# A side bank for the pieces of the softmax bound, and rotary products two steps later

## The chip, the cores and the metric

One Trainium2 chip, all 8 cores. The batch has 8 sequences and each core computes one of them with the same program; nothing passes between cores. The metric is the device time of the slowest core in microseconds (us), median of the runs: 1134.27 us for the kernel before (3 runs, 1133.92 to 1138.67).

## What is computed

The reference, cut to what matters for one sequence of 2048 rows and 1024 columns (16 heads of 64):

```
xn = layernorm(x)
q, k, v = xn @ Wq, xn @ Wk, xn @ Wv            # split into 16 heads of 64
q, k = rope(q), rope(k)                        # t * cos + t_rot * sin
s = softmax(causal(q @ k.T / 8)) @ v @ Wo
h = layernorm(xn) * ln_gamma + ln_beta
y = silu(h @ dequant(fc1_q) + fc1_bias)        # 1024 -> 4096
z = y @ dequant(fc2_q) + fc2_bias              # 4096 -> 1024
out = x + s * silu(xn + 0.5 * z)
```

The weights fc1_q and fc2_q are integers with a scale per 128 rows.

## The kernel before, in words

The program is written for each engine by hand: Python builds one list of instructions per engine (PE is TensorE, VE is VectorE, SC is ScalarE, GP is GpSimd, called POOL in the profile, SP is SyncE, which issues most DMAs), and each engine runs its list in order. `wait` puts a wait on a semaphore into an engine's list, ahead of the next instruction of that engine (lines 57 to 64).

**Stages.** A prologue normalises x, transposes it to `xn` (features on partitions) and computes q, k and part of v for head pair 0. Then comes attention over 8 head pairs. Then fc1 with SiLU (L864, L875), whose result is spilled to DRAM, and fc2 with the output projection (L931, L906).

**Attention steps.** A pair's scores are computed in transposed form, key rows on partitions. For each pair `m` there are four groups of 512 queries (`qg`) with 4, 8, 12 and 16 key tiles of 128, taken two at a time: 2, 4, 6 and 8 steps, 20 per pair, 160 in all. A step issues the scores of two key tiles (L658) into the PSUM tensors ps[0] and ps[1], the exponentials (L679), then some fill work on TensorE, and then the values of the step before (L708) into ps[2]. Masks for the tiles on the diagonal run on VectorE at the beginning of the next step (L690). When a group ends, ScalarE makes the reciprocal of the sum, and at the beginning of the next step VectorE scales the result (`scale`, L734); the next group's values wait for that.

**Fill work.** While attention of pair m runs, TensorE also computes q and k of later pairs and the rest of v. The work is cut into units: one unit is 512 columns of q or k (8 matmuls, L330) or two row tiles of v (16 matmuls of 256 columns, L369), summed in one bank and then emptied by a VectorE CAST (L339 into `raw`, L378 into `v_tm`). The units and the pieces below stand in one list with positions (8 for a unit); before the attention steps about 33 of it are issued, and then each step issues a share of it that the planner weighs by the step's kind (`fill_to`, `kinds`).

**Two fill banks.** The fill work has the two halves of ps[3], `fb[0]` and `fb[1]`. `take_bank` hands them out in turn: it takes number `f_next % 2`, adds one to `f_next`, and makes TensorE wait until the bank's last reader is done (`f_free`). A unit takes a bank at its first matmul.

**Pieces of a bound.** The exponentials of a pair need an upper bound of its scores, from the norms of q and k. It is computed in four small pieces that are put among the matmuls of units: the norms of q and of k (`norm_mm`, L398, four matmuls on the squares, reduced at L410) at positions 38 and 70 from where the pair's units begin, the transposed row maxima (`bound_rows`, L416 and L417, reduced at L420, then L424, ScalarE's L427 and L429, then L432) at 76, and the broadcast to all partitions (`bound_bc`, L438, copied at L440) at 84. As units are 8 long, the first two come after 6 of a unit's 8 parts and the other two after 4. A single piece for the second layernorm (`g2_row`, L523, read at L525) is placed at position 26. Each piece takes a bank by `take_bank` too.

**Rotary products.** When the last unit of q or of k (j = 0 or 1) of a pair is emptied, SP issues four DMAs that copy halves of `raw` crosswise into `swp` (the swap, 128 KB each), and VectorE squares `raw` (L392). Work to be done later is kept in a list: `later(n, fn)` runs fn in the n-th step from now, and `step()` begins a step: it counts `now` up and runs what is due, ahead of everything else in the step. Three steps after the last unit VectorE multiplies `swp` by sine (L448, waiting for the swap), in the next step `raw` by cosine (L452), and in the step behind that, but not before the step in which the scores of the pair before begin, it adds both into `qk` (L459), which the scores of the pair use. Before the first attention step six calls of `step()` run the products of pair 0. Steps with a product are marked `heavy`: the dequantisation of a weight tile (L619, one of 48 spread over the steps, with an SP load and an SP store each) is kept out of such a step unless the plan is two behind.

Of the kernel before, what the change touches and what calls it, by code (L numbers as in the profile page):

```python
# [75 lines left out]
def build_nc():  # L76
# [110 lines left out]
    with ExitStack() as es:  # L187
        def sem(name):
            return es.enter_context(nc.semaphore(name))

        PE, VE, SC, GP, SP = (Eng(sem(n)) for n in ("cPE", "cVE", "cSC", "cGP", "cSP"))
# [25 lines left out]
        now = [0]  # L217
# [3 lines left out]
        def later(n, fn):  # L221
            put_off.append((now[0] + n, fn))
# [77 lines left out]
        f_free = {0: None, 1: None}  # L300
        f_next = [0]
# [7 lines left out]
        def take_bank():  # L309
            b = f_next[0] % 2  # L310
            f_next[0] += 1
            PE.wait(f_free[b])
            return b

        def unit(m, j, tg, bank=None, free=None):

            state = {}

            def one(fc):
                if fc == 0:  # L320
                    if bank is None:
                        state["b"] = take_bank()
                        state["p"] = fb[state["b"]]
                    else:
                        PE.wait(free)
                        state["p"] = bank
                    PE.wait(t_wqk[m], t_ev[4 * tg + 3])
                p = state["p"]
                w = wqk[m % 2][j]
                fn = (lambda e: e.matmul(p, w[:, 128 * fc:128 * (fc + 1)],  # L330
                                         xn[:, S * fc + 512 * tg:S * fc + 512 * (tg + 1)],
                                         start=(fc == 0), stop=(fc == NCH - 1)))
                if fc < NCH - 1:
                    PE.do(fn)
                    return
                tok = PE.tick(fn)
                t_unit[(m, j, tg)] = tok
                VE.wait(tok, t_rope.get((m - 1, j)))
                t_raw[(m, j, tg)] = VE.tick(lambda e: e.tensor_copy(raw[j][:, 512 * tg:512 * (tg + 1)], p))  # L339
                if bank is None:  # L340
                    f_free[state["b"]] = t_raw[(m, j, tg)]
                if tg == 3:
                    swap(m, j)
                    square(m, j)
                    later(3, lambda: rope(m, j))
                    if j == 1 and m + 2 < NP:
                        t_wqk[m + 2] = load_wqk(m + 2, tok)
            return [(1.0, (lambda fc: lambda: one(fc))(fc)) for fc in range(NCH)]
# [43 lines left out]
            t_sq[(m, j)] = VE.tick(lambda e: e.tensor_mul(sq[:], raw[j][:], raw[j][:]))  # L392

        def norm_mm(m, j):
            b = take_bank()
            PE.wait(t_sq[(m, j)], t_gp0)
            for tg in range(4):
                fn = (lambda tg: lambda e: e.matmul(  # L398
                    ps[3][32 * tg:32 * (tg + 1), 512 * b:512 * (b + 1)], hsel[:],
                    sq[:, 512 * tg:512 * (tg + 1)], start=True, stop=True,  # L400
                    tile_position=(0, 32 * tg), skip_group_check=True))(tg)
                if tg < 3:
                    PE.do(fn)
                else:
                    tok = PE.tick(fn)
            t_sqf[0] = tok
            VE.wait(tok)
            if j == 0:
                VE.wait(t_trn.get(m - 1))
            t_nm[(m, j)] = VE.tick(lambda e: e.reduce_max(nm[:, j:j + 1], fb[b], axis=AX.X))  # L410
            f_free[b] = t_nm[(m, j)]

        def bound_rows(m):
            b = take_bank()
            PE.wait(t_nm[(m, 0)], t_nm[(m, 1)], t_c)
            PE.do(lambda e: e.transpose(ps[3][0:1, 512 * b:512 * b + 128], nm[:, 0:1], idn_f[:]))  # L416
            tok = PE.tick(lambda e: e.transpose(ps[3][0:1, 512 * b + 128:512 * b + 256], nm[:, 1:2], idn_f[:]))  # L417
            t_trn[m] = tok
            VE.wait(tok)
            tok = VE.tick(lambda e: e.reduce_max(  # L420
                nm2[0:1, 0:2], ps[3][0:1, 512 * b:512 * b + 256].rearrange("p (a b) -> p a b", b=128), axis=AX.X))
            f_free[b] = tok
            VE.wait(tok)
            tok = VE.tick(lambda e: e.tensor_scalar(  # L424
                nm2[0:1, 2:3], nm2[0:1, 0:1], nm2[0:1, 1:2], 1e-18, ALU.mult, ALU.max))
            SC.wait(tok, t_gp0)
            tok = SC.tick(lambda e: e.activation(nm2[0:1, 3:4], nm2[0:1, 2:3], AF.Ln))  # L427
            SC.wait(tok)
            tok = SC.tick(lambda e: e.activation(nm2[0:1, 2:3], nm2[0:1, 3:4], AF.Exp, scale=0.5,  # L429
                                                 bias=ln8[0:1, 0:1]))  # L430
            VE.wait(tok)
            t_stb[m] = VE.tick(lambda e: e.tensor_scalar(  # L432
                stb[0:1, 0:1], nm2[0:1, 2:3], 1.0, -1.0, ALU.add, ALU.mult))

        def bound_bc(m):
            b = take_bank()
            PE.wait(t_stb[m])
            tok = PE.tick(lambda e: e.matmul(fb[b][:, 0:1], ones_row[0:1, :], stb[0:1, 0:1], start=True, stop=True))  # L438
            VE.wait(tok)
            t_neg[m] = VE.tick(lambda e: e.tensor_copy(negub[:, m:m + 1], fb[b][:, 0:1]))  # L440
            f_free[b] = t_neg[m]

        def rope(m, j):

            def by_sin():
                heavy[0] = True
                VE.wait(t_swap[(m, j)], t_cos)
                VE.do(lambda e: e.tensor_mul(swp[j][:], swp[j][:], sin_t[:]))  # L448

            def by_cos():  # L450
                heavy[0] = True
                tok = VE.tick(lambda e: e.tensor_mul(raw[j][:], raw[j][:], cos_t[:]))  # L452

                later(max(1, 7 + 20 * (m - 1) - now[0]), lambda: add(tok))

            def add(tok):
                heavy[0] = True
                VE.wait(tok, t_last_s.get(m - 2))
                t_rope[(m, j)] = VE.tick(lambda e: e.tensor_add(qb[m % 2][j][:], raw[j][:], swp[j][:]))  # L459

            by_sin()
            later(1, by_cos)
# [55 lines left out]
            VE.do(lambda e: e.tensor_scalar_mul(b2h[:], b2h[:], 0.5))  # L518

        def g2_row():  # L520
            b = take_bank()
            PE.wait(t_g2t[0], t_c)
            tok = PE.tick(lambda e: e.transpose(ps[3][0:16, 512 * b:512 * b + 128], g2t[:, 0:16], idn_f[:]))  # L523
            VE.wait(tok)
            tok = VE.tick(lambda e: e.tensor_copy(g2b[0:16, :], ps[3][0:16, 512 * b:512 * b + 128]))  # L525
            f_free[b] = tok
            SP.wait(tok)
            t_row[0] = SP.dma(sl_g, g2_d[:], g2b[0:16, :])
# [53 lines left out]
        total = sum(c for c, _ in fill)  # L582
        lead = 33.0
        fill_to(15.0)
        for _ in range(6):
            step()
        fill_to(lead)

# [245 lines left out]
        for f in range(NFC):  # L834
# [19 lines left out]
            for tg in range(4):  # L854
# [6 lines left out]
                for fc in range(NCH):  # L861
# [8 lines left out]
                    else:  # L870
                        tok = PE.tick(fn)
# [166 lines left out]
```

How the kernel before makes its waits and increments, by code:

```python
    def tick(self, fn):  # L43
        self.n += 1
        self.items.append(lambda e: fn(e).then_inc(self.sem, 1))
        return (self.sem, self.n)
# [1 line left out]
    def wait(self, *toks):  # L48
        for tok in toks:
            if tok is None:
                continue
            sem, v = tok
            if self.seen.get(sem.num, 0) >= v:
                continue
            self.seen[sem.num] = v
            self.items.append(lambda e, sem=sem, v=v: e.wait_ge(sem, v))
# [1 line left out]
    def dma(self, slot, out, in_):  # L58
        slot.n += 16
        self.items.append(lambda e: e.dma_start(out=out, in_=in_).then_inc(slot.sem, 16))
        return (slot.sem, slot.n)
```

## Time and profile before

| what | value |
|---|---|
| median of the runs | 1134.27 us (1133.92 to 1138.67, 3 runs) |
| profiled execution, its own time | 1132.84 us |
| span of its slowest core (core 2) | 1130.9 us |
| spans of the 8 cores | 1114.1 to 1130.9 us |
| mean granted TensorE clock of core 2 | 0.943 |
| TensorE busy | 970.3 us (86%) |
| VectorE busy | 430.9 us (38%) |
| ScalarE busy | 476.3 us (42%) |

The profile shows one execution on the slowest core. PE is TensorE's matmuls, DVE is VectorE, ACT is ScalarE. In lists of waits each line names an instruction, what released it, the idle time in total, how often, and the longest. In a timeline a line is a start time, a length, an engine, a source line, the operation and its tiles, and in brackets the idle time of the engine just before it with what ended that; several equal instructions are merged (x4). PEclk is the granted clock of TensorE as a share of its full speed.

### The profile page before, as it was taken

Reading aid. Unit: us, or ns where it says so; the run is one execution under the profiler, and the core shown is the slowest. Engines: PE = TensorE matmul, PEld = TensorE weight load, DVE = VectorE, ACT = ScalarE, POOL = GpSimd, SP = SyncE. Lnnn points to the kernel's source line nnn. Section 1 sums busy time; section 2 is a strip of 40 time slices with the busy share of each in tenths; the row PEclk is TensorE's granted clock in tenths of the full one; section 3 lists DMA queues with packets and bytes.
Section 4 is the critical chain, followed back from the end, with each engine's and each line's share of the span. In section 5 each row is a group of like instructions: output and inputs, shape, how many; then the busy total and the mean of one; then the engine's idle time right before and its main releaser. Section 6 shows DMA issues by size and latency. Waiting matters only on the chain.

```text
span 1130.2 us, 14981 instructions; the slowest of 8 cores (1114.1 to 1130.9 us)
## 1 busy us (share of the span) xinstructions
PE 970.3 (86%) x5465; PEld 422.8 (37%) x5465; DVE 430.9 (38%) x644; ACT 476.3 (42%) x616; POOL 19.1 (2%) x42
## 2 busy tenths in 40 slices
PE   3554687888888998798778999999987999999998
PEld 2332222333234432343223444444433444444443
DVE  3552455544555365636463111100002333333333
ACT  2232265557576876686878434434320000000000
POOL 1001000000000000000000000000000000000000
PEclk9876798889899999999889999999998999999999
DMA  7266455445455655553732899976437342244110
GB/s 188 75 171 109 116 135 190 131 143 156 131 161 168 191 134 178 159 185 114 223 114 76 263 294 302 293 160 154 118 93 267 123 146 99 90 140 149 47 66 37
DMA packets 88135, 172.06 MB, mean 152 GB/s; under 512 B 7536, under 2 KB 44544, under 8 KB 86784
## 3 DMA queue, kind: packets, MB, share of 16 engines
q1 hardware_dynamic: 80016, 162.13, 45.2%
q0 software_dynamic: 8048, 8.98, 6.3%
q8 instruction: 45, 0.74, 0.3%
q14 instruction: 26, 0.21, 0.1%
HBM read 133.91 MB, written 37.76 MB: 152 GB/s over the span
## 4 chain that ended last, share of the span: by engine, by line
PE 72%; ACT 8%; DVE 7%; issue 6%; DMA 6%; SPq 1%; DVEq 0%; ACTq 0%; POOL 0%; POOLq 0%
PE ps L931 20%; PE ps L864 20%; PE ps L708 10%; PE ps L330 8%; ACT pb L679 5%; PE ps L658 5%; PE ps L369 4%; PE ps L906 4%; DMA swp<-raw 2%; DVE raw L339 1%; DMA xbuf<-x 1%; ACT linv L726 1%; DMA wv<-wv 1%; DMA ybuf<-y_spill 1%; ACT linv L728 1%
## 5 line engine op out<-in xcount | busy, mean ns | idle before, releaser
L679 ACT ACTIVATE pb<-ps,negub 128x1024 bf16<-128x1024 f32 (+1 forms) x320 | 298.7, 981 | 151.9 <-PE ps L658 148.9
L864 PE MATMUL ps<-xn,w1t 128*128 128x512 bf16 x1024 | 221.2, 379 | 0.0
L330 PE MATMUL ps<-xn,wqk 128*128 128x512 bf16 x512 | 144.8, 409 | 33.5 <-DVE raw L339 20.2
L864 PEld LDWEIGHTS ps<-xn,w1t 128*128 128x128 bf16 x1024 | 100.1, 98 | 120.7 <-issue 0.2
L875 ACT ACTIVATE yst<-ps,b 128x512 bf16<-128x512 f32 x128 | 87.8, 687 | 130.8 <-PE ps L864 130.8
L946 ACT ACTIVATE tf<-tf 128x512 f32<-128x512 f32 x32 | 20.1, 629 | 268.1 <-DVE tf L942 268.1
L931 PE MATMUL ps<-w2a,ybuf 128*128 128x512 bf16 x512 | 117.4, 383 | 8.4 <-DMA ybuf<-y_spill 8.4
L658 PE MATMUL ps<-qk,qk 64*128 64x512 bf16 (+3 forms) x640 | 100.8, 368 | 19.2 <-ACT pb L679 18.2
L708 PE MATMUL ps<-pb,v_tm 128*64 128x512 bf16 (+3 forms) x640 | 97.5, 382 | 21.3 <-DVE pb L690 16.6
L931 PE MATMUL ps<-w2b,ybuf 128*128 128x512 bf16 x512 | 115.7, 379 | 0.0
L369 PE MATMUL ps<-wv,xn 128*128 128x256 bf16 x512 | 72.0, 288 | 27.8 <-DVE v_tm L378 14.5
L708 PE MATMUL ps<-pb,ones 128*64 128x512 bf16 (+3 forms) x640 | 92.3, 368 | 0.0
L339 DVE CAST raw<-ps 128x512 bf16<-128x512 f32 x64 | 44.1, 690 | 111.1 <-PE ps L330 111.1
L330 PEld LDWEIGHTS ps<-xn,wqk 128*128 128x128 bf16 x512 | 43.5, 102 | 102.3 <-issue 71.0
L942 DVE SCALAR_TENSOR_TENSOR tf<-ps,tf 128x512 f32<-128x512 f32 x32 | 22.1, 691 | 143.7 <-PE ps L931 143.7
L931 PEld LDWEIGHTS ps<-w2a,ybuf 128*128 128x128 bf16 x512 | 50.4, 99 | 70.3 <-issue 11.0
L931 PEld LDWEIGHTS ps<-w2b,ybuf 128*128 128x128 bf16 x512 | 50.1, 98 | 60.4
L369 PEld LDWEIGHTS ps<-wv,xn 128*128 128x128 bf16 x512 | 48.5, 102 | 50.6 <-issue 41.8
L658 PEld LDWEIGHTS ps<-qk,qk 64*128 64x128 bf16 x640 | 27.3, 94 | 98.7 <-issue 95.7
L708 PEld LDWEIGHTS ps<-pb,v_tm 128*64 128x64 bf16 x640 | 27.5, 111 | 83.7 <-issue 81.2
L906 PE MATMUL ps<-wo_sb,o_fm 128*128 128x512 bf16 x256 | 57.7, 379 | 0.9 <-ACT yst L875 0.9
L619 DVE SCALAR_TENSOR_TENSOR dqo<-dqi,dqs 128x1024 bf16<-128x1024 int32 x48 | 58.1, 1217 | 0.5 <-issue 0.5
(74 smaller groups left out, 528.5 us busy)
## 6 DMA issues: line engine op xcount, KB each, us to landing
dqi<-fc_q SPq DMA_DIRECT2D x64, 512.0 KB, 5.3
dqs<-fc_scales SPq DMA_DIRECT2D x64, 512.0 KB, 7.3
y_spill<-yst SPq DMA_DIRECT2D x32, 512.0 KB, 6.4
ybuf<-y_spill SPq DMA_DIRECT2D x8, 2048.0 KB, 10.3
w_deq<-dqo SPq DMA_DIRECT2D x48, 256.0 KB, 2.6
xbuf<-x SPq DMA_DIRECT2D x16, 512.0 KB, 5.7
swp<-raw SPq DMA_DIRECT2D x64, 128.0 KB, 4.2
w1t<-w_deq SPq DMA_DIRECT2D x32, 256.0 KB, 6.5
```

Source lines behind the costliest of these rows:

```text
L330: fn = (lambda e: e.matmul(p, w[:, 128 * fc:128 * (fc + 1)], xn[:, S * fc + 512 * tg:S * fc + 512 * (tg + 1)], start=(fc == 0), stop=(fc = ...
L339: t_raw[(m, j, tg)] = VE.tick(lambda e: e.tensor_copy(raw[j][:, 512 * tg:512 * (tg + 1)], p))
L369: fn = (lambda e: e.matmul(z[:, 256 * u:256 * (u + 1)], xn[:, S * fc + 128 * t:S * fc + 128 * (t + 1)], wv[p][:, 256 * fc:256 * (fc + 1)], ...
L619: t_dv[k] = VE.tick(lambda e: e.scalar_tensor_tensor(out, dqi[i][:], -128.0, dqs[i][:], ALU.add, ALU.mult))
L658: fn = (lambda jj, r: lambda e: e.matmul(z[:, 512 * jj + off:512 * (jj + 1)], ka[r:r + 64, 128 * kt:128 * (kt + 1)], qa[r:r + 64, 512 * qg ...
L679: tok = SC.tick(lambda e: e.activation(fap(p, [[512, 2], [1, n]], offset=off), fap(z, [[512, 2], [1, n]], offset=off), AF.Exp, bias=negub[ ...
L708: fn = (lambda what, jj, kt, p, off, w: lambda e: e.matmul(ps[2][64 * jj:64 * (jj + 1), 512 * what + off:512 * (what + 1)], w, p[:, 512 * ...
L864: fn = (lambda k, fc, f, tg: lambda e: e.matmul(ring[k], w1t[f % 4][:, 128 * fc:128 * (fc + 1)], xn[:, S * fc + 512 * tg:S * fc + 512 * (t ...
L875: t_ring[k] = SC.tick((lambda k, f, tg: lambda e: e.activation(yst[f % 3][:, 512 * tg:512 * (tg + 1)], ring[k], AF.Silu, bias=b1[:, f:f + ...
L906: fn = (lambda hf, fc: lambda e: e.matmul(z[:, 512 * hf:512 * (hf + 1)], o_fm[:, S * fc + 128 * t:S * fc + 128 * (t + 1)], wo[:, 1024 * fc ...
L931: fn = (lambda f, wt, lo, hi: lambda e: e.matmul(z[:, lo:hi], ybuf[i][:, 256 * f + 128 * (t % 2):256 * f + 128 * (t % 2) + 128], wt[:, 102 ...
L942: tok = VE.tick((lambda lo, hi: lambda e: e.scalar_tensor_tensor(ff[:, lo:hi], z[:, lo:hi], 0.5, ff[:, lo:hi], ALU.mult, ALU.add))(lo, hi))
```

## The change

There are two edits.

The pieces of a bound and the g2 row no longer call `take_bank` but a new `side_bank`, which takes the same bank number with the same wait and does not count `f_next` up. So a piece uses the bank that the unit under way does not use, and the next unit takes that bank too, where before the next unit took the bank of the unit just finished.

The rotary products begin five steps after the last unit of q or k instead of three. The constant 7 in the earliest step of the sum becomes 9, and the prologue calls `step()` eight times instead of six, so that the counter stands two higher in all attention steps.

```diff
--- before.py
+++ after.py
@@ -309,6 +309,12 @@
         def take_bank():
             b = f_next[0] % 2
             f_next[0] += 1
+            PE.wait(f_free[b])
+            return b
+
+        def side_bank():
+
+            b = f_next[0] % 2
             PE.wait(f_free[b])
             return b
 
@@ -342,7 +348,7 @@
                 if tg == 3:
                     swap(m, j)
                     square(m, j)
-                    later(3, lambda: rope(m, j))
+                    later(5, lambda: rope(m, j))
                     if j == 1 and m + 2 < NP:
                         t_wqk[m + 2] = load_wqk(m + 2, tok)
             return [(1.0, (lambda fc: lambda: one(fc))(fc)) for fc in range(NCH)]
@@ -392,7 +398,7 @@
             t_sq[(m, j)] = VE.tick(lambda e: e.tensor_mul(sq[:], raw[j][:], raw[j][:]))
 
         def norm_mm(m, j):
-            b = take_bank()
+            b = side_bank()
             PE.wait(t_sq[(m, j)], t_gp0)
             for tg in range(4):
                 fn = (lambda tg: lambda e: e.matmul(
@@ -411,7 +417,7 @@
             f_free[b] = t_nm[(m, j)]
 
         def bound_rows(m):
-            b = take_bank()
+            b = side_bank()
             PE.wait(t_nm[(m, 0)], t_nm[(m, 1)], t_c)
             PE.do(lambda e: e.transpose(ps[3][0:1, 512 * b:512 * b + 128], nm[:, 0:1], idn_f[:]))
             tok = PE.tick(lambda e: e.transpose(ps[3][0:1, 512 * b + 128:512 * b + 256], nm[:, 1:2], idn_f[:]))
@@ -433,7 +439,7 @@
                 stb[0:1, 0:1], nm2[0:1, 2:3], 1.0, -1.0, ALU.add, ALU.mult))
 
         def bound_bc(m):
-            b = take_bank()
+            b = side_bank()
             PE.wait(t_stb[m])
             tok = PE.tick(lambda e: e.matmul(fb[b][:, 0:1], ones_row[0:1, :], stb[0:1, 0:1], start=True, stop=True))
             VE.wait(tok)
@@ -451,7 +457,7 @@
                 heavy[0] = True
                 tok = VE.tick(lambda e: e.tensor_mul(raw[j][:], raw[j][:], cos_t[:]))
 
-                later(max(1, 7 + 20 * (m - 1) - now[0]), lambda: add(tok))
+                later(max(1, 9 + 20 * (m - 1) - now[0]), lambda: add(tok))
 
             def add(tok):
                 heavy[0] = True
@@ -518,7 +524,7 @@
             VE.do(lambda e: e.tensor_scalar_mul(b2h[:], b2h[:], 0.5))
 
         def g2_row():
-            b = take_bank()
+            b = side_bank()
             PE.wait(t_g2t[0], t_c)
             tok = PE.tick(lambda e: e.transpose(ps[3][0:16, 512 * b:512 * b + 128], g2t[:, 0:16], idn_f[:]))
             VE.wait(tok)
@@ -582,7 +588,7 @@
         total = sum(c for c, _ in fill)
         lead = 33.0
         fill_to(15.0)
-        for _ in range(6):
+        for _ in range(8):
             step()
         fill_to(lead)
 
```

## Rows read from the trace of the kernel before

**Rows 1.** Busy time by stage: window, length, busy us (instructions) per engine, PEclk, DMA.
```profile
133.00:540.00 407.00, 346.84 (x2389) 140.16 (x2418) 214.55 (x339) 273.80 (x325) 5.38 (x10) 0.96 0.52 159
...
853.00:1131.00 278.00, 271.09 (x1223) 122.74 (x1248) 97.62 (x128) 20.13 (x32) 0.00 (x0) 0.98 0.31 112
```

**Rows 2.** Waits of TensorE, 119 to 614 us: total us, times, longest us.
```profile
PE ps L330 <- DVE raw L339: 19.3, 15, 2.9
PE ps L658 <- ACT pb L679: 18.3, 34, 2.3
PE ps L708 <- DVE pb L690: 17.2, 13, 5.1
PE ps L369 <- DVE v_tm L378: 12.6, 9, 2.8
PE ps L330 <- DVE v_tm L378: 9.3, 1, 9.3
PE ps L708 <- DVE o_fm L734: 4.1, 6, 1.2
```

**Rows 3.** Timeline, one transposed-rows piece and the next unit; idle before in brackets.
```profile
176.93 0.27 PE L417 MATMUL ps<-idn_f,nm 128*1 128x128 f32 x1
...
180.45 1.02 PE L330 MATMUL ps<-xn,wqk 128*128 128x512 bf16 x4 [2.38 <-DVE raw L339]
...
177.31 0.41 DVE L420 TENSOR_REDUCE nm<-ps 1x2 f32<-1x256 f32 x1 [2.64 <-PE ps L417]
...
179.51 0.14 DVE L432 TENSOR_SCALAR stb<-nm 1x1 bf16<-1x1 f32 x1 [1.48 <-ACT nm L429]
179.61 0.69 DVE L339 CAST raw<-ps 128x512 bf16<-128x512 f32 x1
```

**Rows 4.** Timeline, other units behind a piece, TensorE, and one norm's reduction, VectorE.
```profile
131.60 1.01 PE L330 MATMUL ps<-xn,wqk 128*128 128x512 bf16 x2 [1.01 <-DVE raw L339]
...
146.07 0.68 DVE L410 TENSOR_REDUCE nm<-ps 128x1 f32<-128x512 f32 x1
...
147.50 0.59 PE L330 MATMUL ps<-xn,wqk 128*128 128x512 bf16 x2 [1.99 <-DVE raw L339]
...
471.11 0.38 PE L369 MATMUL ps<-wv,xn 128*128 128x256 bf16 x2 [2.22 <-DVE v_tm L378]
...
476.14 0.81 PE L369 MATMUL ps<-wv,xn 128*128 128x256 bf16 x6 [0.94 <-DVE v_tm L378]
...
522.40 0.59 PE L330 MATMUL ps<-xn,wqk 128*128 128x512 bf16 x2 [1.99 <-DVE raw L339]
```

**Rows 5.** Timeline, the first unit of pair 1 at the start.
```profile
125.84 0.68 DVE L378 CAST v_tm<-ps 128x512 bf16<-128x512 f32 x1
...
126.78 0.59 PE L330 MATMUL ps<-xn,wqk 128*128 128x512 bf16 x1 [9.28 <-DVE v_tm L378]
```

**Rows 6.** VectorE's L448 waiting for the swap, and masks behind it: line query, timeline.
```profile
  DMA swp<-raw: 19.6, 6
...
173.08 0.95 PE L708 MATMUL ps<-pb,v_tm 128*64 128x512 bf16 x4 [3.29 <-DVE pb L690]
...
220.51 1.22 DVE L448 TENSOR_TENSOR swp<-swp,sin_t 128x2048 bf16<-128x2048 bf16 x1 [6.07 <-DMA swp<-raw]
...
222.08 0.96 PE L708 MATMUL ps<-pb,v_tm 128*64 128x512 bf16 x4 [5.10 <-DVE pb L690]
...
425.31 0.91 PE L708 MATMUL ps<-pb,v_tm 128*64 128x512 bf16 x4 [2.06 <-DVE pb L690]
```

**Rows 7.** Timeline, a rotary product ahead of a group's scale.
```profile
279.44 1.22 DVE L448 TENSOR_TENSOR swp<-swp,sin_t 128x2048 bf16<-128x2048 bf16 x1
...
281.40 0.62 PE L708 MATMUL ps<-pb,v_tm 128*64 128x512 bf16 x4 [1.17 <-DVE o_fm L734]
```

**Rows 8.** Busy time by window, behind the longest mask wait; columns as rows 1.
```profile
220.00:240.00 20.00, 15.11 (x84) 6.49 (x84) 9.42 (x16) 7.95 (x10) 0.00 (x0) 0.66 0.28 83
```

**Rows 9.** Chain that ended last: start, us, what; the first piece of fc1.
```profile
614.74 10.74 PE ps L864 x49
```

## The prediction

> **What bounds the kernel now.** First the busy time by stage: between 133 us and 540 us, where attention and the projections of the next head pairs share TensorE, TensorE is busy 346.84 of 407 us and ScalarE 273.80; the last stage, fc2 with the output projection, has no such holes, 271.09 of 278 us [rows 1]. So what can be won lies ahead of 614 us, and it is TensorE's waiting. The waits of TensorE from 119 us to 614 us come next [rows 2]: 19.3 and 12.6 us for a CAST that empties a fill bank, 9.3 us once for the same thing at the start, 17.2 us for masks (L690), 18.3 us for exponentials, 4.1 us for the scale of a finished group. The exponentials' waits lie mostly behind 540 us, where no fill work is left and this change does nothing.
>
> The waits for a CAST are 41.2 us in 25 places, and the timeline shows that each follows a piece of a bound. In the example [rows 3] the transposes up to L417 are the piece; four more matmuls end the unit under way, and the next unit starts at 180.45 us, after a wait of 2.38 us, because it must use the bank that the unit under way has just filled. That CAST ran at 179.61 us, behind a VectorE instruction (L432) that itself waited for ScalarE. The other bank had been read by L420 at 177.72 us and lay free. By piece, from the timeline: 13.43 us in 6 places behind the transposed rows (first 2.38 us [rows 3], last 2.22 us at 471.11 us); 12.28 us in 11 places behind the norms (first and last 1.99 us, at 147.50 and 522.40 us); 5.71 us in 6 places behind the broadcast (1.01 us first, at 131.60 us, and 0.94 us last, at 476.14 us [rows 4]); 0.46 us behind the row of g2; and 9.28 us at the start [rows 5].
>
> The other chain starts on VectorE: six times, 19.6 us together, the product by sine stands at the head of VectorE's queue until the swapped copy has landed [rows 6]. Three of these hold up masks, and TensorE waits 3.29, 5.10 and 2.06 us for them [rows 6], 10.45 of the 17.2 us.
>
> **First edit: the next unit takes the piece's bank.** No instruction is added or removed; only which bank, and so which earlier reader, is waited for. The piece's reader stands ahead of the unit's CAST in VectorE's order, so a unit never waits longer than now. But the next piece now takes the bank that the last unit filled, and must wait for that CAST; behind it in TensorE's order stand the rest of its unit and the next scores and values, for which ScalarE waits.
> - Rows pieces: the broadcast follows eight units of fill later, which is four matmuls into the next unit. Where the plan puts scores or values between (three of the six), the wait goes entirely: 13.43 less the 5.58 of the other three, 7.85 us. In the other three the broadcast meets the CAST, and only the four matmuls come early, 1.02 us at each place [rows 3]: 3.06 us. Together 10.9 us.
> - Norms: 12.28 us, less what the reduction still holds back. At the first and the last place it ended just ahead of the CAST (146.07 + 0.68 = 146.75 us against a start at 147.50 us [rows 4]), so about one CAST of 0.69 us is won of 1.99, twice; two others lose some 0.3 us each. 9.0 us.
> - Broadcasts: their reader is a short copy, done while four matmuls still run: all of 5.7 us. Row of g2: 0.5 us.
> - The start: one matmul of the new unit goes ahead, then the broadcast (L438, the next in order) needs the bank of the CAST at 125.84 us [rows 5], which the program puts behind six rotary products. 0.5 of 9.28 us.
>
> Sum 26.6 us. The bounds are nothing (each wait moves to the following instruction) and 41.2 us.
>
> **Second edit: rotary products two steps later.** A step that moves issues three VectorE products (1.22 us each [rows 6]) and no DMA; the swap's DMA stays where it is, so its latency is unchanged and has two more attention steps as cover. The longest wait, 6.07 us [rows 6], needs about that. I take all three mask waits as gone, 10.45 us; if the cover were a step short, the 5.10 us one would keep about 2.
>
> What is passed on the way: dequantisation avoids the products' steps, so its 48 products, SP's stores and loads with them, change places by a few steps; none is added, and SP's swap can come behind a store that waits for its product, a latency again under the two steps. Cost nothing. The sums move by up to two steps: the nearest CAST of the next pair into the same buffer is planned later in the very step that begins with the sum (pair 4 behind pair 3), on the same engine, so no wait; the scores of pair 1 come five steps behind the sum, so TensorE does not wait; for the last pair five steps remain too, and POOL's load of g2 comes behind that. The two extra steps in the prologue only let pair 0's products run before attention as now: nothing.
>
> New places have a price. Counting the plan's steps, the products stand ahead of a group's scale in 13 steps where they stood in 8, and ahead of masks in 16 where they stood in 23. A product ahead of the scale shows at 281.40 us: 1.17 us [rows 7]. Five more such steps cost up to 5.9 us; the present scale waits, 4.1 us [rows 2] over 8 steps, make half a us each, so I take 2.6 us. For masks I take nothing: seven places fewer, but pairs 2 and 6 get three in a row. Net 7.8 us; bounds 0 and 12.5.
>
> **How much reaches the end.** TensorE runs in order, so a wait that goes moves all that follows, until it meets ScalarE or VectorE. ScalarE is busy two thirds of the stage [rows 1] and has room, but masks and scales come in the same order as before. I count 85% of 26.6 + 7.8: 29.2 us. Between 100%, if nothing else binds, and 50%, this lies near the first, since TensorE's busy share is the highest [rows 1].
>
> **The granted clock.** In the stage it is 0.96 on the mean [rows 1], so 346.84 x 0.04 = 13.9 us of work time are lost at the lower of the two levels (1.2 against 2.4 GHz). The loss follows the waits: from 220 to 240 us, behind the 5.10 us wait, the clock is 0.66 and 15.11 x 0.34 = 5.1 us go [rows 8]. I take half of the loss back, 7 us, with 0 and 11 as bounds, because some waits of 1 us and more remain.
>
> Total 36.2 us. The profiled execution took 1132.84 us, 1130.9 of it span; 1132.84 - 36.2 = 1096.6. The median of the runs is 1134.27, 1.4 above it, so the forecast is 1098 us.
>
> A price that I used differently is given by the Trainium skill, TensorE: Matmul & The Clock Gate, section "Back-to-back issue gap": in a stream of weight loads and matmuls it gives about 131 ns for 512 columns. This trace disagrees: 49 of them take 10.74 us, 219 ns each [rows 9]. By the page four matmuls would cover 0.52 us, the three tight rows pieces would give 1.6 instead of 3.06 us and the forecast would be about 1 us higher; the measurement decides.
>
> **Rivals.**
> - The waits are handed on: half of 34.4 us ends at the CAST before the next piece, at masks and at exponentials, and the clock gives nothing back. For it speaks that the piece, the CAST and the next unit follow each other within 4 us [rows 3], so the next wait is near; against it, that most pieces have scores and values in between. 1134.27 - 17.2 = 1117 us.
> - The first edit does not do what it says, since the piece's wait for the last CAST replaces the unit's everywhere. Then only 7.8 x 0.85 = 6.6 us and some 4 us of clock remain: 1124 us. The start [rows 5] is such a place; the free four matmuls speak against it elsewhere.
> - Nothing measurable, within 0.5% of 1134.27 (5.7 us, about what a measurement of this kernel can tell from no change): ScalarE or VectorE sets the pace and TensorE only waits elsewhere. Their busy time, 273.80 and 214.55 of 407 us [rows 1], speaks against it. 1134 us.
> - Slower: a product and a dequantisation meet ahead of scale or masks at the new places. The place is the 29 steps named. At 1.22 us each they cost 35.4 us, and 10.85 of that (4.1 and 17.2 - 10.45 [rows 2]) is paid today. The change loses when the mean price passes (36.2 + 10.85) / 29 = 1.6 us, so only where two such instructions stand ahead: 29 x 2.44 - 10.85 = 60 us, less 36: 1158 us. Against it, the plan skips dequantisation in a product's step unless it is two behind.
>
> The last one rests on order alone: the Trainium skill, PSUM — Partial Sum Buffer, section "Engine vs sequencer instructions", calls VectorE's queue strict FIFO. The trace agrees: the product at 279.44 us runs before the scale for which TensorE then waits [rows 7].
>
> **How the numbers follow.** Forecast 0.70, handed on 0.14, first edit void 0.06, nothing 0.05, slower 0.05. Low end: all 26.6 us, 12.5 us and 9 us of clock give 1086. High end: the handed-on case with 3 us more for scale, 1120. Outside lie the last three cases and a few of the tails, some 0.2. Faster by over 0.5%: 0.70 + 0.14 + 0.04 of the third case = 0.88; within 0.5%: 0.05 + 0.02 = 0.07; slower 0.05.
>
> **What would show it.** In the changed profile: waits of L330 and L369 for L339 and L378 fall from 41.2 us to 15 us or less, 9 of it at the start; new waits of L438, L416 and L398 for L339 or L378 stay under 5 us; L448's wait for the swap falls from 19.6 us to below 3; L708's for masks to 7 or so, for the scale up to 7; the clock from 133 us on rises above 0.97; fc1 (L864) starts near 580 us instead of 614. Wrong it would be if L708's waits for masks or scale, or L658's for exponentials, grow by what the banks lose.

## The result and the profile after

The changed kernel takes 1088.82 us, median of 4 runs (1088.66 to 1090.49), against 1134.1 us (1132.07 to 1138.67) for the kernel before: a ratio of 0.960 with a 95% interval of 0.957 to 0.963. The forecast was 1098 us with a range of 1086 to 1120, so the direction, the mechanism and the range held; the gain was 45.3 us where 36.2 had been worked out, and several sizes were off. Executions in which the cores of one die show a lower granted clock and the time is some per cent longer are left out of the medians and ratios. The profiled execution took 1088.81 us, with a span of 1086.9 us on core 0; the eight cores lie between 1080.4 and 1086.9 us, where they lay between 1114.1 and 1130.9 us before.

In the changed kernel's source the lines below the new function stand six further down: L336 is the q or k unit (before L330), L375 the v unit (L369), L345 and L384 their CASTs (L339, L378), L404, L416, L422, L426, L438 and L444 the pieces of the bound and their readers (L398, L410, L416, L420, L432, L438), L664 the scores (L658), L696 the masks (L690), L714 the values (L708), L740 the scale (L734), L870 fc1 (L864). In the same way L446 is the broadcast's copy, L454, L458 and L465 are the rotary products by sine and by cosine and their sum, L685 the exponentials, L398 the squares and L435 ScalarE's part of the rows piece.

The stage in which attention and fill work share TensorE, as a window that ends 14 us behind the start of a unit's last matmul, where that of [rows 1] ended 4 us behind it (columns as in [rows 1]):

```profile
133.00:510.00 377.00, 340.56 (x2418) 141.68 (x2449) 219.11 (x350) 281.04 (x336) 5.34 (x10) 0.98 0.61 182
```

Busy time is nearly that of before in less time: 340.56 of 377 us, 90%, where it was 346.84 of 407 us, 85% [rows 1]; the granted clock went from 0.96 to 0.98.

The waits of TensorE from 119 us to the end of attention (total us, times, longest us), which answer to [rows 2]:

```profile
PE ps L664 <- ACT pb L685: 17.8, 31, 2.1
...
PE ps L444 <- DVE v_tm L384: 11.2, 2, 9.0
...
PE ps L714 <- DVE pb L696: 8.4, 13, 1.3
...
PE ps L714 <- DVE o_fm L740: 6.0, 9, 1.2
...
PE ps L444 <- DVE stb L438: 3.2, 1, 3.2
...
PE ps L336 <- DVE nm L416: 3.2, 3, 1.4
...
PE ps L444 <- DVE raw L345: 1.8, 1, 1.8
```

The 25 waits of units for CASTs, 41.2 us, are gone as a group. What is left of them hangs on the pieces: 11.2 and 1.8 us at the broadcast L444, of which 9.0 at the start, and 3.2 us where a unit waits for a norm's reduction. Waits for masks fell from 17.2 to 8.4 us, those for the scale rose from 4.1 to 6.0 us, and those for exponentials stayed. No wait of VectorE for the swap is left, where there were 19.6 us [rows 6].

The place of [rows 3] in the timeline of the changed kernel (first TensorE, then VectorE):

```profile
166.26 0.27 PE L423 MATMUL ps<-idn_f,nm 128*1 128x128 f32 x1
...
166.37 1.89 PE L336 MATMUL ps<-xn,wqk 128*128 128x512 bf16 x8
...
170.06 0.16 PE L444 MATMUL ps<-stb,ones_row 1*128 1x1 bf16 x1 [1.80 <-DVE raw L345]
...
166.64 0.41 DVE L426 TENSOR_REDUCE nm<-ps 1x2 f32<-1x256 f32 x1 [0.64 <-PE ps L423]
...
169.12 0.14 DVE L438 TENSOR_SCALAR stb<-nm 1x1 bf16<-1x1 f32 x1 [1.75 <-ACT nm L435]
...
169.22 0.69 DVE L345 CAST raw<-ps 128x512 bf16<-128x512 f32 x1
```

The piece ends with L423 at 166.26 us, and behind it eight matmuls run without a pause: the last four of the unit under way and the first four of the next. Then the broadcast L444 waits 1.80 us for the CAST at 169.22 us, which as before stands behind L438 and its wait for ScalarE. So 2.38 us at the unit became 1.80 us at the broadcast.

The start, which answers to [rows 5]:

```profile
125.08 0.68 DVE L384 CAST v_tm<-ps 128x512 bf16<-128x512 f32 x1
...
125.91 0.16 PE L444 MATMUL ps<-stb,ones_row 1*128 1x1 bf16 x1 [8.96 <-DVE v_tm L384]
```

The broadcast waits 8.96 us for the CAST behind pair 0's products, where the unit had waited 9.28 us.

The first piece of fc1 in the chain of waits (start, us, what):

```profile
571.35 11.46 PE ps L870 x49
```

It begins at 571.35 us instead of 614.74 us [rows 9]; from there to the end 515.6 us go by, 516.2 before. So the whole gain lies ahead of fc1.

To see how much of the waits reaches the end, the table takes all eight cores of a profiled execution. Attention is the time from the first scores to the first matmul of fc1. The waits are sums over TensorE's list of waits for each core: "bank" for a CAST or a piece's reader, "mask", "scale", "exp" for ScalarE. They are taken from 105 us on, so "bank" holds the wait at the start too, which lies ahead of the first scores and so outside attention. "Swap" is VectorE's wait for the swap. "Clock" is the sum, over windows of 4 us, of TensorE's busy time times one less the granted clock. All are means over the cores, in us, good to 0.1 or so.

| kernel | attention | bank | mask | scale | exp | swap | clock |
|---|---|---|---|---|---|---|---|
| before | 476.4 | 41.5 | 16.3 | 4.1 | 18.2 | 18.2 | 20.2 |
| changed | 438.6 | 17.3 | 8.3 | 6.2 | 17.9 | 0 | 12.2 |
| a1_side_only | 462.4 | 17.2 | 23.9 | 6.5 | 19.0 | 22.4 | 19.2 |
| a2_rope_only | 461.2 | 39.5 | 8.3 | 5.1 | 17.8 | 0 | 15.1 |
| a3_one_step | 442.2 | 15.3 | 13.2 | 4.8 | 18.5 | 6.2 | 13.1 |
| a4_norms_only | 473.9 | 33.5 | 19.7 | 3.9 | 17.9 | 18.5 | 23.4 |
| b1_start | 439.9 | 15.1 | 8.3 | 6.5 | 17.8 | 0 | 12.9 |
| b2_late_broadcast | 438.0 | 12.1 | 8.6 | 9.9 | 19.9 | 0 | 13.1 |
| b4_products_last | 429.3 | 17.5 | 3.8 | 1.3 | 18.9 | 0 | 11.9 |

From before to changed the waits fall by 24.2 + 8.0 - 2.1 + 0.3 = 30.4 us and the clock's loss by 8.0 us, 38.4 us together; attention became 37.8 us shorter. Net, each microsecond of TensorE's wait that went is found again at the end. That much follows from the way the table is made: what TensorE runs in attention is the same, so its time there can only change by waits and by the clock. What the table shows beyond it is that no other wait grew by what the banks lost.

### The profile page after: what moved, and what is told of

Its sections match the earlier page's. It is cut to its first block, busy times and chain, and to the rows that moved or that the text cites. A ratio compares the mean times of both kernels' runs of the same rounds, so it can differ in the third digit from the quotient of the medians.

```text
span 1086.9 us, 14927 instructions; the slowest of 8 cores (1080.4 to 1086.9 us)
## 1 busy us (share of the span) xinstructions
PE 951.6 (88%) x5382; PEld 423.6 (39%) x5465; DVE 430.5 (40%) x644; ACT 476.4 (44%) x616; POOL 19.1 (2%) x42
## 4 chain that ended last, share of the span: by engine, by line
PE 75%; ACT 8%; issue 6%; DVE 6%; DMA 4%; DVEq 0%; ACTq 0%; POOL 0%; SPq 0%; POOLq 0%
PE ps L937 20%; PE ps L870 20%; PE ps L714 10%; PE ps L336 8%; PE ps L664 5%; ACT pb L685 5%; PE ps L912 4%; PE ps L375 4%; DMA xbuf<-x 1%; ACT linv L732 1%; DMA wv<-wv 1%; DMA ybuf<-y_spill 1%; ACT linv L734 1%; PE ps L288 1%; DVE swp L454 1%
## 5 line engine op out<-in xcount | busy, mean ns | idle before, releaser
L685 ACT ACTIVATE pb<-ps,negub 128x1024 bf16<-128x1024 f32 (+1 forms) x320 | 298.8, 982 | 109.7 <-PE ps L664 108.3
L870 PE MATMUL ps<-xn,w1t 128*128 128x512 bf16 x1003 | 220.7, 380 | 1.2 <-issue 0.2
L870 PEld LDWEIGHTS ps<-xn,w1t 128*128 128x128 bf16 x1024 | 100.3, 98 | 121.4 <-issue 2.8
L336 PE MATMUL ps<-xn,wqk 128*128 128x512 bf16 x476 | 131.5, 402 | 12.2 <-ACT xn L295 5.1
L664 PE MATMUL ps<-qk,qk 64*128 64x512 bf16 (+3 forms) x640 | 100.1, 360 | 19.3 <-ACT pb L685 17.8
L714 PE MATMUL ps<-pb,v_tm 128*64 128x512 bf16 (+3 forms) x640 | 94.2, 370 | 16.0 <-DVE pb L696 8.4
L714 PE MATMUL ps<-pb,ones 128*64 128x512 bf16 (+3 forms) x640 | 90.3, 360 | 0.0
L345 DVE CAST raw<-ps 128x512 bf16<-128x512 f32 x64 | 44.2, 690 | 107.9 <-PE ps L336 106.6
L375 PE MATMUL ps<-wv,xn 128*128 128x256 bf16 x512 | 69.6, 286 | 12.4 <-DMA wv<-wv 11.9
L336 PEld LDWEIGHTS ps<-xn,wqk 128*128 128x128 bf16 x512 | 43.2, 101 | 71.1 <-issue 37.3
L664 PEld LDWEIGHTS ps<-qk,qk 64*128 64x128 bf16 x640 | 28.6, 94 | 99.6 <-issue 96.4
L375 PEld LDWEIGHTS ps<-wv,xn 128*128 128x128 bf16 x512 | 49.0, 102 | 31.8 <-issue 22.9
L625 DVE SCALAR_TENSOR_TENSOR w2b<-dqi,dqs 128x1024 bf16<-128x1024 int32 x16 | 19.6, 1225 | 102.1 <-DMA dqs<-fc_scales 102.1
L929 DVE TENSOR_SCALAR tf<-xt,mv,r 128x1024 f32<-128x1024 f32 x16 | 12.9, 808 | 115.1 <-DMA xt<-x 115.1
```

Source lines behind the costliest of these rows:

```text
L336: fn = (lambda e: e.matmul(p, w[:, 128 * fc:128 * (fc + 1)], xn[:, S * fc + 512 * tg:S * fc + 512 * (tg + 1)], start=(fc == 0), stop=(fc = ...
L375: fn = (lambda e: e.matmul(z[:, 256 * u:256 * (u + 1)], xn[:, S * fc + 128 * t:S * fc + 128 * (t + 1)], wv[p][:, 256 * fc:256 * (fc + 1)], ...
L625: t_dv[k] = VE.tick(lambda e: e.scalar_tensor_tensor(out, dqi[i][:], -128.0, dqs[i][:], ALU.add, ALU.mult))
L664: fn = (lambda jj, r: lambda e: e.matmul(z[:, 512 * jj + off:512 * (jj + 1)], ka[r:r + 64, 128 * kt:128 * (kt + 1)], qa[r:r + 64, 512 * qg ...
L685: tok = SC.tick(lambda e: e.activation(fap(p, [[512, 2], [1, n]], offset=off), fap(z, [[512, 2], [1, n]], offset=off), AF.Exp, bias=negub[ ...
L714: fn = (lambda what, jj, kt, p, off, w: lambda e: e.matmul(ps[2][64 * jj:64 * (jj + 1), 512 * what + off:512 * (what + 1)], w, p[:, 512 * ...
```

## The experiments

Theory A was that the two edits remove different waits and that each microsecond removed reaches the end; the rivals were that they overlap, or that the waits are handed on.

**One edit at a time: a1_side_only.** The side bank alone:

```diff
-                    later(5, lambda: rope(m, j))
+                    later(3, lambda: rope(m, j))
...
-                later(max(1, 9 + 20 * (m - 1) - now[0]), lambda: add(tok))
+                later(max(1, 7 + 20 * (m - 1) - now[0]), lambda: add(tok))
...
-        for _ in range(8):
+        for _ in range(6):
```

> The side bank alone, rotary products three steps after the last unit as before. Theory A (the two edits remove different waits, and each us of TensorE's wait that goes reaches the end): the fill-bank waits fall by 24 us as in the changed kernel, L448 still waits about 19 us for the swap and L714 about 17 us for masks; with some 5 us of clock the time is 1105 us (1100 to 1109). Rival B (the edits overlap: VectorE, held up by the swap, also delays what reads the banks, so one edit alone takes most): 1095 us or less. Rival C (alone it hands its waits on to the masks): 1115 us or more.

Measured: 1112.85 us, ratio 0.982 (0.978 to 0.985), between A and C. Lines of TensorE's waits, and the swap's of VectorE:

```profile
PE ps L714 <- DVE pb L696: 25.5, 18, 4.5
...
PE ps L444 <- DVE v_tm L384: 9.8, 2, 9.0
...
DVE swp L454 <- DMA swp<-raw: 23.3, 9, 5.9
```

The bank waits fell as in the changed kernel, from 41.5 to 17.2 us, but the waits for masks rose, from 16.3 to 23.9 us on the mean of the cores, and VectorE's wait for the swap from 18.2 to 22.4 us. TensorE gets through the three steps sooner, the swap takes about as long as before (6.7 us from the first of its four issues to the last landing, mean of all swaps and cores, against 6.4 before and 6.3 in the changed kernel), so VectorE stands longer at the product, and the masks behind it come later. The longest of these waits, first VectorE, then TensorE:

```profile
216.30 1.23 DVE L454 TENSOR_TENSOR swp<-swp,sin_t 128x2048 bf16<-128x2048 bf16 x1 [4.48 <-DMA swp<-raw]
...
217.87 0.96 PE L714 MATMUL ps<-pb,v_tm 128*64 128x512 bf16 x4 [4.52 <-DVE pb L696]
```

Followed back on VectorE from the mask to the last instruction that had itself waited, 11.8 us of the mask waits stand behind a wait for the swap, 7.1 before (means of the cores): 4.7 of the 7.6 us. Another 3.0 stand behind products that had not waited for it.

Of 24.3 us some 11 were handed on (7.6 to masks, 2.4 to the scale, 0.8 to exponentials); 13.5 us are left, and attention became 14.0 us shorter.

**a2_rope_only.** The later products alone: the kernel before, with the three lines above changed the other way and `take_bank` in all pieces.

> The rotary products two steps later alone, banks handed out in turn as before. Theory A: the swap's 19.6 us of wait on VectorE go, L708's waits for masks fall by 8 to 9 us, its waits for the scale rise by 2; the bank waits stay near 41 us, less some 2 us where VectorE was late; with some 5 us of clock the time is 1119 us (1115 to 1123). Rival B (overlap): 1110 us or less. Rival C (the freed time is lost again at the banks): 1128 us or more.

Measured: 1119.0 us, ratio 0.987 (0.982 to 0.992), as A said. Waits of TensorE:

```profile
PE ps L330 <- DVE raw L339: 16.8, 13, 2.7
...
PE ps L369 <- DVE v_tm L378: 12.9, 9, 3.1
...
PE ps L708 <- DVE pb L690: 8.2, 12, 1.3
PE ps L330 <- DVE v_tm L378: 7.8, 1, 7.8
```

VectorE no longer waits for the swap, the masks' waits fall to 8.2 us, and the bank waits stay: 16.8 + 12.9 + 7.8 us.

In attention time the edits alone give 14.0 and 15.2 us, together 37.8 us: 8.6 us more than the sum. In the table's columns 7.6 us of it are mask waits that the first edit alone adds and that do not come beside the second, 1.9 are waits for the scale and exponentials, 1.9 the clock, less 2.0 us of bank waits that either edit alone takes away. So neither A's simple sum nor an overlap holds; the edits complete each other. The ratios, 0.982 and 0.987 against 0.960, say the same.

**a3_one_step.** Both edits, the products one step later instead of two (4, 8 and 7 in the three lines).

> Both edits, but the rotary products one step later than before instead of two. If the second edit gains by covering the swap's latency, one step (about 3 us) covers four of the six waits of 2.1 to 3.7 us whole and leaves about 3 us of the 6.07 us one: L448 waits 3 to 6 us for the swap, time 1092 us (1090 to 1096). If it gains mainly by the other places of the products among masks and scales (23 to 16 mask steps), the time differs by what the new places cost and not by the swap's wait: L448 waits under 1 us and the time is 1095 us or more. If two steps cost more places than they cover, 1087 us or less.

Measured: 1094.07 us, ratio 0.965 (0.961 to 0.968). One line of TensorE's waits and one of VectorE's, on the slowest core:

```profile
PE ps L714 <- DVE pb L696: 14.2, 13, 2.9
...
DVE swp L454 <- DMA swp<-raw: 8.4, 4, 3.0
```

The swap still holds VectorE for 3.4 to 9.8 us, 6.2 us on the mean, and masks cost 13.2 us instead of 8.3. It is the cover of the swap's latency that counts: no step, one and two steps leave 22.4, 6.2 and 0 us of wait for it. The second step is worth 3.6 us of attention; the ratios alone, 0.965 and 0.960, are too close to part the two.

**a4_norms_only.** The kernel before, with the side bank in the norm pieces alone.

```diff
         def norm_mm(m, j):
-            b = take_bank()
+            b = side_bank()
```

> The side bank for the norm pieces alone (11 of the 25 places, 12.3 us of waits of which about 9 us can go), everything else as before. If each us of TensorE's wait reaches the end: bank waits fall by 9 us from 41, time 1134 - 9 - 1 to 2 of clock = 1123 us (1120 to 1126). If only half reaches the end: 1129 us; if the waits are handed on to the next bank: 1133 us.

Measured: 1129.81 us, ratio 0.996 (0.993 to 0.999), which is the 1129 us of the case in which half reaches the end; the interval, 1 to 8 us, leaves a third to most of the 9 us open. Waits of TensorE:

```profile
PE ps L714 <- DVE pb L696: 19.8, 13, 4.7
...
PE ps L375 <- DVE v_tm L384: 10.5, 6, 2.8
...
PE ps L336 <- DVE raw L345: 9.7, 7, 4.0
```

On the mean of the cores the bank waits fell by 8.0 us, close to the 9 expected, and the masks' rose by 3.4; clock losses rose by 3.2 us, and attention became 2.5 us shorter. It is like a1's picture in small: the mask waits behind a wait for the swap rose by 3.0 us (10.1 against 7.1). But the swap's own wait hardly rose (18.5 against 18.2 us), and why the clock's loss rose was not tried.

**What is left at the start: b1_start.**

```diff
-                 (26.0, (0.1, lambda: g2_row()))]
+                 (34.0, (0.1, lambda: g2_row()))]
...
-        fill_to(15.0)
+        fill_to(17.2)
```

> The changed kernel, with the fill ahead of pair 0's rotary products going on to the end of the second v unit, so that its CAST stands ahead of the products on VectorE, and the g2 row put from position 26 to 34. In the changed kernel the broadcast L444 waits 8.96 us for that CAST and the scores begin at 131.9 us, though the last product ends at 125.2 us. Theory A (the wait at the start is only a matter of order): L444's wait there shrinks to 2 or 3 us, the scores begin 5 to 6 us earlier and the time is 1083 us (1081 to 1085). Rival (the two units that move ahead come back as waits for their CASTs behind the products): 1087 us or more.

Measured: 1092.65 us, ratio 0.960 (0.953 to 0.966), no better than the changed kernel (0.960). Waits of TensorE:

```profile
PE ps L336 <- DVE negub L446: 5.1, 1, 5.1
...
PE ps L444 <- DVE v_tm L384: 2.8, 2, 2.2
```

L444's wait at the start shrank as expected, but a new one of 5.1 us stands beside it: the next unit takes the broadcast's bank, and the broadcast's copy L446 now stands behind pair 0's products on VectorE. The rival held, though in another place than the one it named. The scores begin 2.6 us earlier (127.9 against 130.5 us on the mean of the cores), and attention is 1.3 us longer.

**b2_late_broadcast.**

```diff
-                extra.append((at_pos + 84, (0.1, (lambda m: lambda: bound_bc(m))(m))))
+                extra.append((at_pos + 92, (0.1, (lambda m: lambda: bound_bc(m))(m))))
```

> The changed kernel, with the broadcast of a bound at position 92 instead of 84, one unit later. Theory A (in the three tight places TensorE waits at the broadcast for the CAST of the unit before, which stands behind VectorE's wait for ScalarE): L444's two waits of 1.8 and 2.2 us behind 140 us go, and the time is 4 us lower, 1085 us (1084 to 1087). Rival (the wait moves on to the next unit or to masks): 1088 us or more.

Measured: 1093.05 us, ratio 0.958 (0.952 to 0.965); attention 438.0 us instead of 438.6. Waits of TensorE:

```profile
PE ps L664 <- ACT pb L685: 19.9, 36, 1.9
...
PE ps L714 <- DVE o_fm L740: 9.9, 8, 2.8
...
PE ps L444 <- DVE v_tm L384: 7.4, 1, 7.4
...
PE ps L404 <- DVE sq L398: 3.4, 5, 1.0
```

L444's two waits behind 140 us went as expected, and so did its 3.2 us for L438. The bank waits fell by 5.2 us in all, the scale's rose by 3.7, the exponentials' by 2.0, and the norm pieces' waits for the squares by 2.5. The rival held: the waits moved on. That the copy L446 keeps VectorE waiting ahead of a scale fits this, but was not tried by itself.

**The price of the new places: b4_products_last.** A step's scale and masks go ahead of its rotary product.

```diff
-            step()
             for fn in at_next:
                 fn()
             at_next.clear()
             if prev and prev[2] >= 2 * prev[1]:
                 for kt in (2 * prev[2], 2 * prev[2] + 1):
                     mask(prev[0], prev[1], kt)
+            step()
```

> The changed kernel, with each step's scale and masks ahead of its rotary product on VectorE instead of behind it. Price of the new places as I had it in the sum (2.6 us for the scale, nothing for the masks): L714's waits for the scale fall from 6.2 to about 3.5 us, those for masks stay near 8, time 1086 us (1085 to 1088). If the masks paid as well: their waits fall to 5 us or less and the time is 1083 us or less. If VectorE's order does not matter here: no change, 1088 to 1090 us.

Measured: 1092.07 us (1083.06 to 1097.22), ratio 0.957 (0.950 to 0.964). The total is unclear here, since fc1 and fc2 differed by more from core to core in the profiled execution (511.2 to 527.8 us behind the start of fc1, 511.6 to 517.2 in the changed kernel), but attention is not: 429.3 instead of 438.6 us. Waits of TensorE:

```profile
PE ps L714 <- DVE pb L696: 3.7, 7, 1.3
...
PE ps L714 <- DVE o_fm L740: 1.1, 2, 0.9
```

The scale's waits fell from 6.2 to 1.3 us and the masks' from 8.3 to 3.8, on the mean of the cores. So the products ahead of masks are paid for too, some 4.5 us, though not as a new price: followed back on VectorE, the mask waits behind products that had not waited for the swap are 5.3 us before, 5.1 in the changed kernel and 0.2 here. The Trainium skill, PSUM — Partial Sum Buffer, section "Engine vs sequencer instructions", calls VectorE's queue strict FIFO, and this run agrees: order alone took 9.4 us of waits away.

**b5_all_three.** b1, b2 and b4 together.

> The three edits together on the changed kernel. If each takes away a wait of its own: 5.5 + 4 + 3 us, 1076 us (1074 to 1080). If they hand waits on to one another: 1082 us or more.

Measured: 1078.25 us, ratio 0.947 (0.940 to 0.953), within the first expectation though b1 and b2 alone gave nothing that could be measured. The mean span of the cores, over the executions of each run, is 1069.7 us here, 1077.9 in b4, 1083.9 in b1 and 1083.1 in b2, against 1083.5 for the changed kernel: beside b4 the two edits bring some 8 us that they did not bring alone. By what path was not tried.

**The three runs on one chip: c0, c1, c2.** c0_changed_again is the changed kernel, c2_products_last_again is b4, and c1_start_and_last is b4 with the start mended further, so that the broadcast's copy too stands ahead of the products:

```diff
-                 (26.0, (0.1, lambda: g2_row()))]
+                 (34.0, (0.1, lambda: g2_row()))]
...
-        fill_to(15.0)
+        fill_to(18.3)
```

> The changed kernel itself once more, beside the two that follow on one chip: 0.960 of before.

> Scale and masks ahead of the products as in b4_products_last, and the fill at the start going on past the broadcast, so that its copy L446 too stands ahead of pair 0's products (in b1_start the copy stood behind them, and the next unit waited 5.1 us for it). If order alone sets both: L444's wait at the start falls from 9 to about 2.5 us, L446 holds up nothing, the scores begin about 4 us earlier, and with 9 us from the products the time is 13 us below the changed kernel, 0.948 of before. If the 9 us of attention are lost behind it: 0.955 or more.

> b4_products_last once more, to set it against the changed kernel on one chip: the attention stage was 9 us shorter there, but on that chip the stages behind it differed by more between cores. If those 9 us reach the end: 0.952 of before, 9 us below the changed kernel; if not: 0.957 or more.

Measured:

| kernel | median us | ratio to before | attention, mean of cores | fc1 begins, mean of cores |
|---|---|---|---|---|
| c0_changed_again | 1090.41 | 0.960 (0.955 to 0.965) | 438.6 | 569.9 |
| c2_products_last_again | 1086.53 | 0.955 (0.951 to 0.959) | 429.1 | 559.3 |
| c1_start_and_last | 1079.33 | 0.951 (0.946 to 0.956) | 430.8 | 555.6 |

The start of c1_start_and_last in the timeline:

```profile
118.82 0.16 PE L444 MATMUL ps<-stb,ones_row 1*128 1x1 bf16 x1 [0.63 <-DVE v_tm L384]
...
119.08 0.16 DVE L446 COPY negub<-ps 128x1 f32<-128x1 f32 x1 [0.41 <-PE ps L444]
...
123.73 2.35 DVE L465 TENSOR_TENSOR qk<-raw,swp 128x2048 bf16<-128x2048 bf16 x2
...
126.23 0.93 PE L664 MATMUL ps<-qk,qk 64*128 64x512 bf16 x4 [3.91 <-DVE qk L465]
```

The broadcast waits 0.63 us, its copy is done ahead of the products, and the units run beside them; TensorE then waits 3.91 us for the last product itself, L465, which the first scores need. That wait is for VectorE's work on the products themselves; no run tried to shorten it. The scores begin 6.5 us earlier than in c0 on the mean of the cores (124.8 against 131.3 us), attention is 7.8 us shorter, and fc1 begins 14.3 us earlier; against c2 it is 3.7 us. The median is 11.1 us below c0's where 13 were expected, that of c2 3.9 us where 9 were: its ratio, 0.955, lies between the two cases on record. The mean span of the cores, over these executions, fell by at least as much: 1084.6 us in c0, 1076.6 in c2 and 1073.0 in c1. The intervals of c0 and c1 just touch, so c1 is shown to be better by its stage times and mean spans more than by its ratio.

## Why the prediction was right, and where its sizes were off

- **First edit, 26.6 us.** 24.2 us went on the mean of the cores. The start gave 0.3 of 9.28 us, as worked out. Where the broadcast is tight the wait met the CAST as said, in two of the three places, but without the gain of 1.02 us that the sum gave to each: 1.80 us at the broadcast stand in place of 2.38 at the unit, and 2.22 in place of 1.87. In the third place the wait of 1.33 us went entirely. The three gave 1.6 us instead of 3.06, most of what is missing. Two units still wait 1.4 us each for a norm's reduction, as said, at the first and at the last norm.
- **Second edit, net 7.8 us.** The swap's waits went entirely. The masks' waits fell by 8.0 us instead of 10.45, and the scale's rose by 2.1 where 2.6 was taken: net 5.9 us. The 10.45 us were the wrong entry. Of the three waits only two, 3.29 and 5.10 us, stand right behind a product that had waited for the swap; on the mean of the cores such waits are 7.1 us, and all of them went. The third, 2.06 us at 425.31 us [rows 6], stands behind the product by cosine and a wait for ScalarE, in the step after the swap's:

```profile
423.69 0.14 DVE L432 TENSOR_SCALAR stb<-nm 1x1 bf16<-1x1 f32 x1 [0.86 <-ACT nm L429]
423.76 1.20 DVE L452 TENSOR_TENSOR raw<-raw,cos_t 128x2048 bf16<-128x2048 bf16 x1
424.89 0.47 DVE L690 TENSOR_TENSOR pb<-pb,msk 128x256 bf16<-128x256 bf16 x2
```

"For masks I take nothing" held for new waits: 5.3 us behind products before, 5.1 after. That these 5 us could be had as well was overlooked; b4_products_last shows it.

- **How much reaches the end, 85%.** This was the step furthest off. For the changed kernel it is all of the net 30.4 us, within a microsecond. For the first edit alone it would have been about half, 13.5 of 24.3 us, with the masks as receivers: that is the first rival, and it is what the kernel would have done without the second edit. The prediction took one share for both edits and did not see that the second edit decides it for the first. In the sum this hid the two errors above: the edits' terms, 34.4 us together, were 4.3 us above the 30.1 measured, and the share took 5.2 us off. That the two nearly cancel is luck.
- **The clock, 7 us.** 8.0 us on the mean of the cores.
- **The slowest core.** The sum was made for one core. The mean span of the cores fell by 37.9 us (1121.9 to 1084.0), close to the 36.2 of the sum; but the slowest core stood 9.0 us above the mean before and 2.9 us after. These 6 us, and 1.3 us by which the medians differ more than the profiled executions do, make up the rest: 37.9 + 6.1 + 1.3 = 45.3 us. The sum was read from the slowest core of before, core 2, and that core stood above the mean in every part: its first scores came 3.6 us later, its attention was 3.0 us longer, and 2.4 us more went by from fc1 on. What the slowest core has too much of is only in part attention's, then, and the sum had no term for it. The split rests on one execution of either kernel; on the chip of c0_changed_again, over 8 executions of before and 5 of the changed kernel, the mean span fell by 41.0 us and the slowest core's lead over it by 4.4 (10.7 to 6.3).
- **The other rivals.** The first edit was not void, but one part of that case is real: 2.2 and 1.8 us of L444's waits and the 9.0 us at the start are the CAST that the next piece now waits for. The slower case, two VectorE instructions ahead of masks or scale at the new places, did not come: those waits are 14.5 us in all, 10.85 had been counted as already paid, and b4_products_last shows 10.2 us of them behind products.

## What to carry to other kernels

Two buffers that are handed out in turn serialise when a short use slips in between: let the short use borrow the free one and hand it on. Before counting a wait as won, look at what is in order behind it on the helping engine: here the time won at the banks went to the masks as long as VectorE stood waiting for a DMA at a fixed number of steps, and the two edits together gave more than their sum. In a queue that runs in order, put what the bottleneck waits for ahead of what nobody waits for yet.

## What the runs showed that I had not expected

- Two edits that gave 14.0 and 15.2 us of attention alone gave 37.8 us together.
- The clock's loss follows the waits more than the busy time: it is 20.2 us in the kernel before, 19.2 with the side bank alone although 24 us of bank waits were gone, 15.1 with the later products alone and 12.2 with both. That it is the long waits behind the swap that cost clock fits this and [rows 8], but was not tried; a4_norms_only, with fewer bank waits and the swap's waits as before, lost 23.4 us.
- A single copy of the swap landed sooner in the changed kernel, a median of 2.8 us from issue to landing against 4.5 us on the slowest cores, with nothing changed in it; why was not tried. The whole swap did not: its four copies took 6.3 us against 6.4 on the mean of all swaps and cores.
- The cores drew together: 16.8 us between the fastest and the slowest before, 6.5 us after in the profiled executions, and 21.3 against 10.5 us on the mean of the executions on c0's chip.
